# A four-layer transformer on eight cores: the weight loads of layers 1 to 3 and the scratch fills are issued inside the first layer's attention

## The edit

The fill tiles, their semaphores, the fills and the loads move into a small class. Its fills of the two tiles are made by GpSimd at the head of layer 0's attention. SyncE issues the four scratch fills in the third head's slot (pair 1, first head), and the 66 loads in ten shares of six or seven, every tenth load to a share, one share behind the stacks of each head from pair 1 to pair 5. In the feed-forward block SyncE only waits for all of it.

```diff
+class LateLoads:
+    def __init__(self, c, ctx, loads, scratch_fills):
+        self.nc, self.loads, self.scratch_fills = c.nc, loads, scratch_fills
+        self.fills = {value: c.sb(ctx, f"l1_fill{n}", [P, PITCH], F32) for n, value in enumerate((0.0, NOWHERE))}
...
+    def fill_steps(self):
+        for value, fill in self.fills.items():
+            self.nc.gpsimd.memset(fill[:, :], value).then_inc(self.filled, 1)
+
+    def clear_steps(self, sp):
+        sp.wait_ge(self.filled, len(self.fills))
+        for scratch, value in self.scratch_fills:
+            sp.dma_start(scratch.rearrange("u (r x) -> r u x", x=PITCH),
+                         self.fills[value][:, :].rearrange("p (z x) -> p z x", z=1).broadcast_to([P, UT, PITCH])).then_inc(self.cleared, 16)
+
+    def load_steps(self, sp, share, shares):
+        for dst, src in self.loads[share::shares]:
+            sp.dma_start(dst, src).then_inc(self.loaded, 16)
+
+    def wait_steps(self, sp):
+        sp.wait_ge(self.loaded, 16 * len(self.loads))
+        sp.wait_ge(self.cleared, 16 * len(self.scratch_fills))

-def attention_twice_phase(c, tag, q_dram, k_dram, vh, heads_out):
+def attention_twice_phase(c, tag, q_dram, k_dram, vh, heads_out, late):
...
+    LATE = 5
...
                     if real(head - 1, HB):
                         second_stacks(head - 1, 1 - j)
 
+                    if i == 1 and j == 0:
+                        late.clear_steps(sp)
+                    if 1 <= i < 1 + LATE:
+                        late.load_steps(sp, 2 * (i - 1) + j, 2 * LATE)
+
...
                 nc.gpsimd.memset(v[j][:, :, DH:DH + 1], 1.0).then_inc(made_once, 1)
+            late.fill_steps()
             every_pair(pool, pair)
...
+    late = LateLoads(c, held, loads, scratch_fills)
...
         @block.sync
         def _(sp):
-            sp.wait_ge(filled, len(fills))
-            for scratch, value in scratch_fills:
-                sp.dma_start(scratch.rearrange("u (r x) -> r u x", x=PITCH),
-                             fills[value][:, :].rearrange("p (z x) -> p z x", z=1).broadcast_to([P, UT, PITCH])).then_inc(cleared, 16)
-            for dst, src in loads:
-                sp.dma_start(dst, src).then_inc(loaded, 16)
-            sp.wait_ge(loaded, 16 * len(loads))
-            sp.wait_ge(cleared, 16 * len(scratch_fills))
-
-        @block.gpsimd
-        def _(pool):
-            for value, fill in fills.items():
-                nc.gpsimd.memset(fill[:, :], value).then_inc(filled, 1)
+            late.wait_steps(sp)
```

More of the change, by code:

```diff
@@ L1085, in _ @@
                         light_left(head, half)
-def attention_twice_phase(c, tag, q_dram, k_dram, vh, heads_out):
+class LateLoads:
+    def __init__(self, c, ctx, loads, scratch_fills):
+        self.nc, self.loads, self.scratch_fills = c.nc, loads, scratch_fills
+        self.fills = {value: c.sb(ctx, f"l1_fill{n}", [P, PITCH], F32) for n, value in enumerate((0.0, NOWHERE))}
+        self.filled = c.sem(ctx, "l1_fills_made")
+        self.cleared = c.sem(ctx, "l1_scratch_cleared")
+        self.loaded = c.sem(ctx, "weights_loaded")
+    def fill_steps(self):
[13 more added lines that the diff above has]
+def attention_twice_phase(c, tag, q_dram, k_dram, vh, heads_out, late):
     nc = c.nc
@@ L1541, in layer0 @@
         heads_out = c.mixed[:, :, :].rearrange("p t d -> p (t d)").rearrange("p (u x) -> p u x", u=UT)
-        attention_twice_phase(c, "l0_att", q_dram, k_dram, vh, heads_out)
+        attention_twice_phase(c, "l0_att", q_dram, k_dram, vh, heads_out, late)
         project_out_phase(c, "l0_out", heads_out, w["l0_out"][:, :])
@@ L1555, in layer0 @@
         added = c.sem(ctx, "l0_ffn_added")
[L1556 to L1559, removed]
         block = ctx.enter_context(nc.Block())
```

## The program it belongs to

```python
x = L0_attn_input_sequence                      # (2, 1024, 128) float32
xn = _layernorm(x, axis=-1)
s = _L0_attn_ref(xn, w_qkv, w_out)              # 16 heads of 8, softmax over 1024 keys
g = _silu(_L0_ffn_ref(xn, k0, k1, k2, s0, s1, s2))   # 256 -> 512 -> 512 -> 128, weights +1/-1
x = x + s * g
...                                             # layer 1: relative positions within 64, int8 feed-forward
...                                             # layer 2: one head of 128, binary feed-forward
...                                             # layer 3: relative shift, experts with top 2 of 8
```

## Where the time went without the edit

| what | value |
|---|---|
| time, median of 3 runs | 1118.8 us |
| the profiled execution, its slowest core (core 7), span | 1119.3 us |
| spans of the eight cores | 1096.4 to 1119.3 us |
| mean granted TensorE clock, cores 0 to 3 and 4 to 7 | 0.869 and 0.868 of full speed |
| PE busy | 897.7 us, 80% of the span |
| DVE busy | 679.0 us, 61% |
| ACT busy | 586.0 us, 52% |
| layer 0's attention block, first-pass scores | 40.5 to 239.6 us |
| layer 0's feed-forward block, first matmul to last residual add | 271.9 to 318.6 us |
| DMA moved between 255 and 345 us | 12.69 MB |

### One profiled run, no edit

How to read it: one execution, slowest core, us unless ns; L and a number is a source line. 1 busy time by engine, 2 the same in 40 slices (tenths; PEclk the granted TensorE clock), 3 DMA queues, 4 the chain that set the end, 5 groups by cost and what they waited for, 6 DMA issues and landing times. The chain is left out here.

```text
span 1119.3 us, 19012 instructions; the slowest of 8 cores (1096.4 to 1119.3 us)
## 1 busy us (share of the span) xinstructions
PE 897.7 (80%) x7106; PEld 500.8 (45%) x7106; DVE 679.0 (61%) x1147; ACT 586.0 (52%) x1139; POOL 158.6 (14%) x340
## 2 busy tenths in 40 slices
PE   3499999998924379889999999998749536888858
PEld 2033333334412125555555555555526424666646
DVE  2677888851006185755667656771244656999954
ACT  2067787775204156755678756775324224444422
POOL 0100100000000200100000100010000006666600
PEclk9599999999976556987899978999769867999979
DMA  2211111102862575755567755731000032111100
GB/s 55 83 49 44 49 54 47 47 22 81 200 173 76 159 233 173 208 173 167 167 202 247 220 167 167 229 117 56 0 1 1 1 95 61 47 46 47 36 1 5
DMA packets 117179, 112.09 MB, mean 100 GB/s; under 512 B 20688, under 2 KB 104704, under 8 KB 117088
## 3 DMA queue, kind: packets, MB, share of 16 engines
q1 hardware_dynamic: 115024, 110.36, 32.9%
q10 hardware_dynamic: 2064, 0.52, 0.2%
HBM read 64.72 MB, written 45.91 MB: 99 GB/s over the span
## 5 line engine op out<-in xcount | busy, mean ns | idle before, releaser
L1310 DVE TENSOR_REDUCE l_att_negmax<-psum 128x1 f32<-128x1024 f32 x128 | 155.8, 1224 | 44.7 <-PE psum L1231 44.6
L1357 ACT ACTIVATE l_att_probsT<-psum 128x512 f32<-128x512 f32 x256 | 148.8, 597 | 45.7 <-PE psum L1250 43.9
L992 DVE TENSOR_REDUCE l_att_negmax<-psum 128x1 f32<-128x1024 f32 x128 | 156.7, 1224 | 4.4
L1036 ACT ACTIVATE l_att_probsT<-psum 128x512 f32<-128x512 f32 x172 | 103.2, 602 | 52.3 <-PE psum L883 47.4
L990 DVE TENSOR_TENSOR psum<-psum,l_att_bias 128x256 f32<-128x256 f32 (+1 forms) x128 | 53.0, 414 | 110.2 <-PE psum L862 83.2
L1250 PE MATMUL psum<-l_att_qb,l_att_kb 75*128 75x512 bf16 x256 | 97.5, 384 | 0.3
L1231 PE MATMUL psum<-l_att_ka,l_att_qa 72*128 72x512 bf16 x256 | 83.2, 409 | 15.5 <-DMA l_att_ka<-l_k_dram 13.3
L1264 PE MATMUL psum<-l_att_probsT,l_att_v 128*32 128x256 f32 x1024 | 81.6, 391 | 0.3 <-issue 0.2
L862 PE MATMUL psum<-l_att_k_last,l_att_q 72*128 72x512 bf16 (+4 forms) x208 | 66.4, 387 | 17.6 <-DMA l_att_k_last<-l_k_last_dram 17.3
L569 ACT ACTIVATE l_att_probs<-psum,l_att_negmax 128x1024 f32<-128x1024 f32 x32 | 35.7, 1115 | 74.8 <-DVE l_att_negmax L517 74.6
L878 PE MATMUL psum<-ident,l_att_windows 128*128 128x128 f32 x352 | 73.3, 301 | 1.0 <-ACT l_att_probsT L1036 0.7
(11 more groups left out here) (377 smaller groups left out, 1585.3 us busy)
## 6 DMA issues: line engine op xcount, KB each, us to landing
l_bias_scratch<-l_att_bias_rows SPq DMA_DIRECT2D x16, 1024.0 KB, 9.7
l_att_bias<-l_bias_scratch SPq DMA_DIRECT2D x16, 1024.0 KB, 8.8
l_band_scratch<-l_att_windows SPq DMA_DIRECT2D x32, 512.0 KB, 5.0
l_att_band<-l_band_scratch SPq DMA_DIRECT2D x16, 1024.0 KB, 6.0
l_bias_scratch<-l_fill SPq DMA_DIRECT2D x2, 1536.0 KB, 8.6
l_band_scratch<-l_fill SPq DMA_DIRECT2D x2, 1536.0 KB, 17.2
l_att_qa<-l_q_dram SPq DMA_DIRECT2D x16, 144.0 KB
l_att_ka<-l_k_dram SPq DMA_DIRECT2D x16, 144.0 KB
```

What stands on the lines that cost most here:

```text
L992: nc.vector.tensor_reduce(negmax[head % 2][:, u:u + 1], flat, AX.X, ALU.max, negate=True).then_inc(maxed, 1)
L1036: nc.scalar.activation(probsT[n % NP][:, half * CH:(half + 1) * CH], turned_bank[half], ACT.Exp).then_inc(probs_ready[half], 1)
L1310: nc.vector.tensor_reduce(negmax[j][:, u:u + 1], score_bank[s % 2].rearrange("p a n -> p (a n)"), AX.X, ALU.max, negate=True).then_inc(max ...
L1357: nc.scalar.activation(probsT[s % NP][:, h * CH:(h + 1) * CH], turned_bank[h], ACT.Exp).then_inc(probs_ready[h], 1)
```

## Measured

The edit cost 9.8% of the run time.

| | before | after |
|---|---|---|
| time, median | 1122.37 us (4 runs, 1113.14 to 1127.02) | 1235.62 us (4 runs, 1225.76 to 1252.40) |
| ratio to before | 1 | 1.098, 95% interval 1.092 to 1.105 |
| slowest core of the profiled execution | core 7, 1119.3 us | core 2, 1224.0 us |
| spans of the eight cores | 1096.4 to 1119.3 us | 1139.4 to 1224.0 us |
| granted clock, lowest and highest core | 0.859 and 0.883 | 0.787 and 0.847 |

The change made the kernel slower by 9.8%. The cores, close together before, now lie 85 us apart, and their order follows the granted clock. Three views of the changed kernel's slowest core tell where the time went.

A forecast was written before the change was run, and what follows sets the result against it. TensorE, never idle in the attention from 70 to 240 us, was taken to pay any delay there in full. Sum: -15.8 + 7 + 1 - 1 = -9 us, so 1110 us, range 1101 to 1117 us.

The forecast's parts named there:

- The end of the feed-forward block: Gap between layer 0's last residual add and the next block's first matmul: shrinks from 17.2 to 1.4 us, removing 15.8 us.
- the meeting of the engines: What stays of the gap after layer 0's last residual add once everything has landed: about 1.4 us.
- The place of the stall: Layer 0's attention: stacks issued only after fills and seven loads, about 86 us, while TensorE wants them at 85.8 us.
- The size of the stall: Layer 0's attention: delayed stacks land about 92 to 93 us, a new stall of about 7 us, once.
- The later shares: Nine later load shares in the attention: 3 to 4 us of issue in about 4.8 us slack per head, nearly hidden.
- The clock behind the stall: Attention after the stall: a lower granted clock adds 1 us.
- The clock ahead of layer 1: Idle stretch ahead of layer 1, where the clock was low: being shorter, it takes off 1 us.
- The strongest way to the other side: Attention: large-weight shares fill the queue, ten slots each stall TensorE about 3 us, about 1137 us; slower by over 1%: 0.06.

## Review

### Why the prediction was wrong

**The outcome and its cause.** 1110 us (1101 to 1117) was forecast, with a chance of 0.06 for slower by over 1%, and 1235.62 us came, 9.8% more than before. The main cause: the four scratch fills, put ahead of one head's stacks in SyncE's queue, left TensorE idle for 11.4 to 14.2 us once; the granted clock fell to 0.50, and stayed there for another 90 to 260 us in an attention whose every head then takes 23.7 us in place of 12.87 us. With TensorE kept busy through that wait by 64 multiplications of the identity, and all transfers as the change has them, the kernel took 1120.52 us, as long as before the change; with the four fills alone moved, it took 1238.40 us; with a wait of 12.3 us put into the old kernel and nothing moved, it took 1250.39 us.

**The end of the feed-forward block: right.** The prediction took 15.8 us off, because the next block began 17.2 us after the last residual add only for the loads' sake. The distance is now 0.5 us, and on core 2 the block with its gap is 15.5 us shorter. With only the loads moved, the kernel took 1109.76 us against 1130.56 us on the same chip (ratio 0.982, interval 0.965 to 0.999), near what this term alone says. The number was in part luck: the meeting of the engines, put at 1.4 us, measured 0.5 us, and the distance before was 17.2 us on core 7 but 16.0 us on core 2.

**The place of the stall: right.** The prediction put one stall at the fifth head, behind the fills and the first share of loads, and had SyncE free for the stacks at about 86 us. It was at 85.76 us, but by errors that cancel: on core 2 the fills began at 66.75 us and not at 68.6 us, they and the first load took 12.5 us in place of 13.4 us, and the other six loads took 6.5 us in place of about 4 us.

**The size of the stall: too small.** 7 us was forecast, 13.2 us came on core 2. TensorE wanted the stacks at 84.65 us, 1.1 us earlier than forecast. The larger part lies in their landing: they were given 3 to 4 us for it, as if the queue were nearly empty; the last of them landed about 9 us after its issue, in a stretch where the queue moved 179 GB/s on the mean against 327 before it. The prediction held that the transfers, over by about 88 us, would set no later time. The last fill landed at 89.7 us, and with the fills alone moved, the stacks had been issued by 83 us and still the last landed only at 94.5 us: there the transfers set the time, not the issues. The Trainium skill, "DMA: Bandwidth & Descriptors", section "Queues, rings and completion order", says that on each DMA engine descriptors are consumed in ring order; the 11.5 us from the end of the issue to the landing in that run agree.

**The later shares: right.** They were to be nearly hidden, and no head behind the first stall waits for its stacks; with only the loads moved, TensorE has no wait for stacks between 60 and 230 us.

**The clock behind the stall: the step that failed.** The prediction added "1 us for a lower granted clock behind the stall", as if the clock would return with the work. It measured ten to eleven heads at 10.8 us each on the slowest core, about 116 us. A stall of the size that was forecast would have brought the same loss of the clock: the old kernel with a wait of 6.7 us at that place took 1176.39 and 1234.12 us. In the changed kernel with 36 multiplications of the identity in the wait, which took 1233.78 us, even the 4.4 to 5.5 us of idleness that were left brought the clock down on all six cores that had them. The Trainium skill, "TensorE: Matmul & The Clock Gate", section "HAM oscillation — how this bites in real kernels", describes waits for transfers that bring the gate down between bursts of matmuls; the fall here, from 1.00 to 0.50 in a wait of 13.2 us, agrees. That section's kernel falls again at every such wait, whereas here one wait was enough for 90 to 260 us of matmuls without a gap.

**The clock ahead of layer 1: not seen in the sum.** The prediction took off 1 us because the idle stretch ahead of layer 1, where the clock was low, would be shorter. The first matmul of that block does run at the higher clock now (0.30 us against 0.45 us), but all that follows the feed-forward block took 1.9 us more on core 2, for a reason that stays open.

**What could have been read beforehand.** The old kernel's own windows gave a warning, though no proof. In the head of the attention TensorE was busy 83 to 92% of the time and still at 0.50; the clock rose when a run of dense float32 identity matmuls, which the code puts there, came by. The matmuls between 42 and 59 us are the first-pass scores and one small bf16 transpose. The run, then windows of the old kernel's core 7:

```profile
59.02 3.25 PE L1471 MATMUL psum<-ident 128*128 128x128 f32 x18
```

```profile
42.00:50.00 8.00, 6.62 (x13) 0.80 (x13) 8.00 (x8) 0.00 (x0) 0.00 (x0) 0.50 0.01 5
50.00:58.00 8.00, 7.32 (x15) 1.01 (x15) 7.94 (x7) 1.55 (x2) 0.98 (x5) 0.50 0.25 75
58.00:60.00 2.00, 1.90 (x8) 1.45 (x8) 2.00 (x3) 0.00 (x0) 0.00 (x0) 0.50 0.00 0
60.00:62.00 2.00, 2.00 (x15) 2.00 (x14) 0.49 (x1) 0.00 (x0) 0.98 (x5) 0.68 0.28 85
62.00:66.00 4.00, 3.87 (x24) 1.28 (x23) 2.96 (x3) 3.36 (x6) 0.00 (x0) 1.00 0.28 89
```

A stage that got its clock only with a special run of matmuls should have been asked what it would do without one: that the clock returns by itself could not be read from any row, and it needed a price among the rivals. The strongest way to the other side was named as stalls of 3 us in each of ten slots (1137 us), a mechanism that did not occur; the one that did was not among the rivals.

**Still open.** Why the cores recover at such different times was not tried. The traces narrow it: in the five profiled executions whose clock fell in the attention, all 38 returns came 1.7 to 3.1 us after the last of the four transposes of a head's output parts, and these transposes passed 203 times at 0.50 without one. What singles out the times that were followed by a return stays open. Nor was a run of identity matmuls behind the wait tried, in place of one that covers it.

### What to carry to other kernels

Before anything large is put into a queue that feeds a stage bound by TensorE, count what lies ahead of the stage's next operands when they are issued, in bytes and not only in issue time; here 66 loads in small shares were free, and 6 MB in one piece was not. Price an idle stretch of TensorE in such a stage by what the rest of the stage costs at half the clock, not by its own length, and look in the old trace for stretches that are busy at 0.50: they warn that the clock may not come back as soon as the work does. A busy share of 100% tells nothing of pace; read the granted clock and the number of matmul records in the window beside it.

### What the runs showed of the hardware

- TensorE can be busy without a gap and stay at the lower granted clock: 250 us at 50.00 of 50.00 us busy and 0.50 on the slowest core. Ahead of the rise on that core at 357.0 us came, from 354.59 us on, four dense 128x128 float32 transposes; they had come by once in each of the ten heads before without a rise.

```profile
354.59 1.12 PE L1313 MATMUL psum<-ident,l_att_out_parts 128*128 128x128 f32 x4
...
355.93 1.06 PE L1270 MATMUL psum<-l_att_ka,l_att_qa 72*128 72x512 bf16 x2
...
358.02 0.60 PE L1270 MATMUL psum<-l_att_ka,l_att_qa 72*128 72x512 bf16 x2
```

- Every return of the clock in this attention came at that place of a head: 38 of 38, over the changed kernel, the one with the fills alone moved, the old one with either wait and the changed one with 36 identity multiplications.
- One idle stretch of 4.4 to 5.5 us was enough to bring the clock from 1.00 to 0.50, on six cores of six.
- When the clock returned differed widely between cores: between 190 and 357 us in one execution of the changed kernel. This is also why the changed kernel's cores lie 85 us apart.
- Beside 0.50 and 1.00 the records show a granted clock of 0.81 on two cores from 61 to 187 us in one execution; those two did not fall to 0.50 where no idle stretch was left.
